# FFN in two column halves of 16 blocks, and the attention's P transposed by transfers instead of TensorE

## The diff under test

1. P of units 12 to 63 is transposed by SyncE's transfers (`p_dma`) from SBUF to a ring of eight units (`pts`), and multiplied by V six half steps behind the scores. Units 0 to 11 stay with TensorE.
2. All 16 row tiles behind the first norm are transposed by transfers.
3. There are no images in DRAM. W1 is loaded straight from its float32 input, cast on the way, block by block, and so is W2.
4. The FFN has two halves of 16 column blocks each: 64 units of h for all 2048 tokens, then 32 output blocks summed over 16 blocks of h; then the same for the other half. The sum of the first half is added to the residual rows, stored to DRAM and loaded again for the second half.
5. The output projection begins two half steps later.

```diff
-WO_HS = [21 + 2 * w for w in range(16)] + [53, 57, 59, 61, 63, 64, 65, 66]
+  + tuple(f"w1_in{i}" for i in range(16)) + tuple(f"w2_in{i}" for i in range(4)) \
+  + tuple(f"zf_in{i}" for i in range(4)) + tuple(f"zf_st{i}" for i in range(4)) + tuple(f"out{i}" for i in range(4))
+
+U_DMA = 12
+WO_HS = [23 + 2 * w for w in range(16)] + [55, 57, 59, 61, 63, 64, 65, 66]
 WO_BY_HS = {i: w for w, i in enumerate(WO_HS)}
 WO_IN_B6 = (20, 22)
 
 LN1_HS = [WO_HS[2 * t + 1] + 1 for t in range(12)]
 LN1_BY_HS = {i: t for t, i in enumerate(LN1_HS)}
-Z1_STEP = {(i + 1) // 2: t for t, i in enumerate(LN1_HS[:11])}
-X1_DMA = 9
-X1_STEP = {(i + 1) // 2 + 1: t for t, i in enumerate(LN1_HS[:X1_DMA])}
+LOADS_BY_HS = {i + 3: t + 6 for t, i in enumerate(LN1_HS) if t + 6 < NT}
+X1_BY_HS = {i + 1: t for t, i in enumerate(LN1_HS)}
...
+def pt_at(u):
+
+    return u % 4, 16 * ((u - U_DMA) // 4 + 1)
...
+    w1h = at("w1h", [128, 16384], BF16, offset=a_wq)
+    h2T = at("h2T", [128, 8192], BF16, offset=a_wq + 32768)
+    h3T = at("h3T", [128, 8192], BF16, offset=a_w2)
+    w2h = at("w2h", [128, 16384], BF16, offset=a_w2 + 32768)
...
-    pts = at("pts", [128, 2048], BF16, offset=a_w2 + 8192)
-    lams = at("lams", [128, 1024], F32, offset=a_w2 + 12288)
+    pts = at("pts", [128, 8192], BF16, offset=a_w2 + 8192)
...
+        for i in range(HS + 1):
+            if i in LN1_BY_HS and LN1_BY_HS[i] < 11:
+                z1_store(e, LN1_BY_HS[i])
+            if U_DMA <= i - 3 < NU:
+                p_dma(e, i - 3)
+            if i in X1_BY_HS and X1_BY_HS[i] < 11:
+                x1_dma(e, X1_BY_HS[i])
...
+        for n in range(3):
+            zf_load(e, n)
+        for n in range(2 * NT - 1):
+            t = n % NT
+            if n < NT:
+                e.wait_ge(sem["z2"], 2 * t + 2)
+                e.dma_start(rows(z1_d, t), zf(t)).then_inc(sem[f"zf_st{t % 4}"], 16)
+            else:
+                for jh in range(2):
+                    e.wait_ge(sem["nrm2"], 2 * t + jh + 1)
+                    e.dma_start(bass.AP(out_d, t * 128 * 1024 + jh * 512, [[1024, 128], [1, 512]]),
+                                zf(t, jh)).then_inc(sem[f"out{t % 4}"], 16)
+            if n + 3 < 2 * NT:
+                zf_load(e, n + 3)
+        e.wait_ge(sem["nrm2"], 31)
+        e.dma_start(bass.AP(out_d, 15 * 128 * 1024, [[1024, 128], [1, 512]]), zf(15, 0)).then_inc(sem["out3"], 16)
         for n in range(4):
             e.wait_ge(sem[f"out{n}"], 128 if n < 3 else 112)
         e.wait_ge(sem["out_l"], 16)
         e.nop()
 
+    def zf_load(e, n):
+        t = n % NT
+        if n < 4:
+            last = (14, 15, 10, 11)[n]
+            if n < 2:
+                e.wait_ge(sem["nrmb"], 3 + n)
+            else:
+                e.wait_ge(sem["nrm"], last + 1)
+            e.wait_ge(sem[f"z_st{SLOT[last]}"], 16 * (TURN[last] + 1))
+        elif n < NT + 4:
+            e.wait_ge(sem[f"zf_st{n % 4}"], 16 * (n // 4))
+        else:
+            e.wait_ge(sem[f"out{n % 4}"], 32 * ((n - NT) // 4))
+        if n < NT:
+            e.wait_ge(sem[f"z_st{SLOT[t]}"], 16 * (TURN[t] + 1))
+        else:
+            e.wait_ge(sem[f"zf_st{t % 4}"], 16 * (t // 4 + 1))
+        e.dma_start(zf(t), rows(z1_d, t)).then_inc(sem[f"zf_in{t % 4}"], 16)
...
+    def p_dma(e, u):
+        b, _ = pt_at(u)
+        e.wait_ge(sem["psc"], u + 1)
+        e.wait_ge(sem["av_mm"], (u - 8) // 2 + 1)
+        e.dma_start_transpose(ap(pts, 8192, 128, 0, (u % 8) * 1024, (128, 8), (1, 128)),
+                              pex[:, (u % 4) * 1024:(u % 4) * 1024 + 1024]).then_inc(sem[f"pt{b}"], 16)
...
-            if 14 <= i < 65:
-                image_dma(e, i - 14)
+            if i >= 50 and not odd and i < 66:
+                w1_load(e, i - 50)
+                w1_load(e, i - 49)
...
+        e.wait_ge(sem["b7_mm"], B7_AT[("wo", 31)])
+        for f in range(16):
+            w2_load(e, f)
+        for f in range(16, 32):
+            w1_load(e, f)
+        e.wait_ge(sem["y_mm"], 32)
+        for f in range(16, 32):
+            w2_load(e, f)
+
+    def w1_load(e, f):
+        if f >= 16:
+            e.wait_ge(sem["h_mm"], 48 + f - 15)
+        elif f % 2:
+            e.wait_ge(sem["b7_mm"], B7_AT[("k", 24 + f // 2)])
+        else:
+            e.wait_ge(sem["b6_mm"], B6_AT[("q", 24 + f // 2)])
+        e.dma_start(w1h[:, w1_place(f):w1_place(f) + 1024],
+                    bass.AP(w1_d, f * 128 * 1024, [[1024, 128], [1, 1024]])).then_inc(sem[f"w1_in{f % 16}"], 16)
+
+    def w2_load(e, f):
+        e.dma_start(w2_at(f, 0, 1024), bass.AP(w2_d, f * 128 * C, [[C, 128], [1, 1024]])).then_inc(
+            sem[f"w2_in{f % 16 // 4}"], 16)
...
-    def image_dma(e, n):
-        if n < 32:
-            fb, cc = divmod(n, 8)
-            e.dma_start(bass.AP(w1img_d, fb * 8192 + cc * 1024, [[32768, 128], [1, 1024]]),
-                        bass.AP(w1_d, cc * 128 * FF + fb * 1024, [[FF, 128], [1, 1024]])).then_inc(sem[f"w1img{fb}"], 16)
-        else:
-            f = n - 20
-            e.dma_start(bass.AP(w2img_d, f * 1024, [[32768, 128], [1, 1024]]),
-                        bass.AP(w2_d, f * 128 * C, [[C, 128], [1, 1024]])).then_inc(sem[f"w2img{f // 4}"], 16)
...
         def av_pair(g):
             n = g // 4
-            e.wait_ge(sem["tr_out"], TR_AT[("t", 2 * g + 1)])
+            if 2 * g < U_DMA:
+                e.wait_ge(sem["tr_out"], TR_AT[("t", 2 * g + 1)])
+            else:
+                for u in (2 * g, 2 * g + 1):
+                    b, v = pt_at(u)
+                    e.wait_ge(sem[f"pt{b}"], v)
...
-                               pts[:, c * 1024 + (hh * 2 + kb) * 256:c * 1024 + (hh * 2 + kb) * 256 + 256],
+                               ap(pts, 8192, 128, 0, (2 * g + c) % 8 * 1024 + hh * 512 + kb * 128, (256, 2), (1, 128)),
...
-        def h_unit(gi, f):
-            n = 32 * gi + f
+        def h_unit(n):
+            half, gi, fa = n // 64, n % 64 // 16, n % 16
+            f = 16 * half + fa
             if n < 4:
 
                 e.wait_ge(sem["ex"], 63 + n // 2)
             else:
                 e.wait_ge(sem["gelu"], n - 3)
-            if gi == 0 and f % 8 == 0:
-                e.wait_ge(sem[f"w1_in{f // 8}"], 16)
-            if f == 0:
-                if gi == 0:
-                    e.wait_ge(sem["x1t0"], 16 * ((X1_DMA + 1) // 2))
-                    e.wait_ge(sem["x1t1"], 16 * (X1_DMA // 2))
-                if gi >= 2:
-                    e.wait_ge(sem["tr_out"], TR_AT[("x1", 4 * gi + 3)])
+            if gi == 0:
+                e.wait_ge(sem[f"w1_in{fa}"], 16 * (half + 1))
+            if n < 64 and fa == 0:
+                e.wait_ge(sem["x1t0"], 32 * (gi + 1))
+                e.wait_ge(sem["x1t1"], 32 * (gi + 1))
             for cc in range(8):
                 o = gi * 4096 + cc * 512
                 i = mm(sc_ps[:, (n % 4) * 512:(n % 4) * 512 + 512], w1_at(f, cc), x1T[:, o:o + 512], cc == 0, cc == 7)
             i.then_inc(sem["h_mm"], 1)
 
-        def y_unit(gi, tt, jh):
-            n = 8 * gi + 2 * tt + jh
+        def y_unit(n):
+            half, t, jh = n // 32, n % 32 // 2, n % 2
+            gi, tt = divmod(t, 4)
             if n >= 4:
                 e.wait_ge(sem["z2"], n - 3)
             elif n == 2:
                 e.wait_ge(sem["rsm"], 2)
-            if n == 31:
+            if n == 63:
                 return y_last()
-            for f in range(32):
-                if n < 2 and f % 4 == 0:
-                    e.wait_ge(sem[f"w2_in{f // 4}"], 64 if f < 12 else 16)
-                if tt == 0 and jh == 0:
-                    e.wait_ge(sem["gelu"], 32 * gi + f + 1)
-                i = mm(y_ps[n % 4], hT[:, f * 512 + tt * 128:f * 512 + tt * 128 + 128], w2_at(f, jh), f == 0, f == 31)
-                if n == 0 and f == 15:
-                    router_back()
+            for fa in range(16):
+                if n % 32 == 0 and fa % 4 == 0:
+                    e.wait_ge(sem[f"w2_in{fa // 4}"], 64 * (half + 1))
+                if tt == 0 and jh == 0 and fa == 0:
+                    e.wait_ge(sem["gelu"], 64 * half + 16 * gi + 16)
+                i = mm(y_ps[n % 4], h_at(gi, fa, tt * 128, 128), w2_at(fa, jh * 512, 512), fa == 0, fa == 15)
...
+            if i in WO_BY_HS:
                 wo_unit(WO_BY_HS[i])
-            if 0 <= u - 2 < NU and (u - 2) % 2 and i < 65 and i != 13:
+            if 0 <= u - 2 < U_DMA and (u - 2) % 2 and i != 13:
                 av_pair((u - 2) // 2)
             if i == 65:
-                p_transpose(61)
-                wo_unit(22)
+                av_pair(29)
+            if i == 66:
                 av_pair(30)
-            if i == 66:
-                wo_unit(23)
-                h_unit(0, 0)
-                p_transpose(62)
+                h_unit(0)
             if i == 67:
-                h_unit(0, 1)
-                p_transpose(63)
-                h_unit(0, 2)
+                for n in range(1, 5):
+                    h_unit(n)
                 av_pair(31)
```

(230 more changed lines are left out.)

68 lines of the change are left out of this document (25 added, 43 removed).

## What the kernel has to compute

```python
qkv = x @ Wqkv.T                                    # x: (8, 2048, 1024)
scores = einsum("bhnqd,bhnkd->bhnqk", qc, kc) * dh**-0.5 * lam[None, :, :, None, :]
attn = softmax(scores)                              # 8 chunks of 256, 16 heads
x = layernorm(x + einsum("bhnqk,bhnkd->bhnqd", attn, vc).reshape(B, T, C) @ Wout.T + bout)
probs = softmax(x @ Wr.T)                           # 8 experts, the last one is used
h = gelu(x @ W1[7] + b1[7])                         # (2048, 4096) on each core
x = layernorm(x + (h @ W2[7] + b2[7]) * probs[..., 7:8])
```

## Baseline

| | |
|---|---|
| time, median of 3 runs (lowest to highest) | 765.63 us (764.28 to 767.76) |
| the profiled execution: its time, span of its slowest core | 766.4 us, 764.8 us |
| spans of the 8 cores | 760.9 to 764.8 us |
| PE busy | 751.2 us, 98% |
| VectorE, ScalarE, GpSimd busy | 44%, 42%, 28% |
| mean granted clock, slowest core | 0.999 |
| moved by the DMA engines | 81.56 MB, mean 107 GB/s |

### Profiler output for the unedited kernel

The page is one execution under the profiler, slowest core; times in us unless marked ns, Lnnn a source line. Parts: engine busy times, 40 slices in busy tenths (PEclk is TensorE's granted clock), DMA queues, the critical chain, the costliest instruction groups (busy, mean ns, idle before and its releaser), DMA issues.

```text
span 764.8 us, 13248 instructions; the slowest of 8 cores (760.9 to 764.8 us)
## 1 busy us (share of the span) xinstructions
PE 751.2 (98%) x4323; PEld 362.4 (47%) x4323; DVE 333.2 (44%) x670; ACT 317.9 (42%) x819; POOL 214.7 (28%) x396
## 2 busy tenths in 40 slices
PE   8999999999999999999899999999999999999996
PEld 3655554555555555444444444444444444444444
DVE  1567677777777676452245200154200354100333
ACT  6676766666666766223300244200333100444010
POOL 9245776677666766320000000000000000000000
PEclk9999999999999999999999999999999999999999
DMA  8999999889867689799712200013100021100121
GB/s 144 168 160 194 164 143 153 131 139 155 151 130 140 123 172 245 199 193 263 261 56 78 88 1 1 1 57 109 55 1 1 1 102 64 56 1 1 39 72 56
DMA packets 38227, 81.56 MB, mean 107 GB/s; under 512 B 12816, under 2 KB 13072, under 8 KB 37008
## 3 DMA queue, kind: packets, MB, share of 16 engines
q0 software_dynamic: 14832, 28.84, 27.9%
q1 hardware_dynamic: 23040, 51.08, 22.9%
q10 hardware_dynamic: 288, 0.79, 0.4%
HBM read 90.39 MB, written 30.41 MB: 158 GB/s over the span
## 4 chain that ended last, share of the span: by engine, by line
PE 88%; DMA 5%; ACT 3%; issue 1%; DVE 1%; POOL 1%; ACTq 0%; DVEq 0%; SPq 0%; POOLq 0%
PE b_ps L426 39%; PE sc_ps L426 29%; PE av_ps L426 9%; PE tr_ps L426 7%; PE tr_ps L602 3%; DMA w2sb<-w2img 3%; DMA wqkvT<-wv 2%; ACT pex L879 2%; DVE nm L984 1%; ACT x1bf L848 1%; PE tr_ps L443 0%; DVE bns L1026 0%; ACT vtok L905 0%; POOL pex L375 0%; POOL xT L310 0%
## 5 line engine op out<-in xcount | busy, mean ns | idle before, releaser
L426 PE MATMUL sc_ps<-x1T,w1r 128*128 128x512 bf16 x768 | 169.0, 379 | 0.0
L874 ACT ACTIVATE hT<-sc_ps,cst_sb 128x512 bf16<-128x512 f32 x128 | 87.6, 687 | 174.0 <-PE sc_ps L426 174.0
L375 POOL TENSOR_SCALAR pex<-pex,rr 128x256 bf16<-128x256 bf16 x256 | 117.3, 472 | 97.0 <-DVE rr L955 96.7
L879 ACT ACTIVATE pex<-sc_ps,nm 128x256 bf16<-128x256 f32 x256 | 118.2, 488 | 37.0 <-DVE nm L984 37.0
L426 PE MATMUL b_ps<-xT,wqkvT 128*128 128x512 bf16 x512 | 121.5, 380 | 0.4 <-ACT vtok L900 0.4
L426 PEld LDWEIGHTS sc_ps<-x1T,w1r 128*128 128x128 bf16 x768 | 74.9, 98 | 88.6
L426 PE MATMUL b_ps<-w2sb,hT 128*128 128x512 bf16 (+1 forms) x512 | 108.4, 372 | 0.0
L1084 DVE SCALAR_TENSOR_TENSOR xres<-bbc,p,xres 128x1024 f32<-128x1024 f32 x16 | 20.5, 1280 | 158.3 <-ACT xres L917 158.3
L984 DVE TENSOR_REDUCE nm<-sc_ps 128x4 f32<-128x1024 f32 x64 | 74.9, 1213 | 10.2 <-PE sc_ps L426 10.2
L426 PEld LDWEIGHTS b_ps<-w2sb,hT 128*128 128x128 bf16 x512 | 50.0, 98 | 57.3
L426 PEld LDWEIGHTS b_ps<-xT,wqkvT 128*128 128x128 bf16 x512 | 46.1, 98 | 54.5 <-issue 9.2
(11 more groups left out here) (108 smaller groups left out, 617.5 us busy)
## 6 DMA issues: line engine op xcount, KB each, us to landing
w1img<-w POOLq DMA_DIRECT2D x32, 256.0 KB, 8.2
xres<-z1d SPq DMA_DIRECT2D x16, 512.0 KB, 3.3
out<-xres SPq DMA_DIRECT2D x31, 256.0 KB, 2.1
w1r<-w1img SPq DMA_DIRECT2D x3, 2048.0 KB, 20.8
xring<-x SPq DMA_DIRECT2D x10, 512.0 KB, 7.8
z1d<-xring SPq DMA_DIRECT2D x10, 512.0 KB, 6.9
w2img<-w POOLq DMA_DIRECT2D x20, 256.0 KB, 4.8
w2sb<-w2img SPq DMA_DIRECT2D x5, 1024.0 KB, 20.3
```

Of the source, the lines that this page charges most:

```text
L375: k = e.tensor_scalar(q, q, rr[:, (u % 2) * 4 + j:(u % 2) * 4 + j + 1], 1.0, ALU.mult, ALU.mult)
L426: return e.matmul(out, lhsT, rhs, start=start, stop=stop, skip_group_check=True)
L874: e.activation(hT[:, f * 512:f * 512 + 512], sc_ps[:, (n % 4) * 512:(n % 4) * 512 + 512], AF.Gelu, bias=cst[:, f:f + 1], scale=1.0).then_i ...
L879: return e.activation(pex[:, (u % 4) * 1024 + j * 256:(u % 4) * 1024 + j * 256 + 256], sc_ps[:, (u % 2) * 1024 + j * 256:(u % 2) * 1024 + ...
```

## Measured

Slower: a run takes 1.1% more time than it did.

The changed kernel took 775.23 us (median of 4; before in the same call 766.69 us). The ratio is 1.011, with a 95% interval of 1.0084 to 1.0137: slower by 1.1%. One of the four executions of each kernel was a slow one (789.72 and 899.15 us), which counts in these medians but not in the ratio. The profiled execution took 774.2 us; its slowest core spans 772.6 us, while the other seven span 755.5 to 762.6 us. Before, the cores lay within 4 us of each other.

A forecast was written before the change was run, and what follows sets the result against it. TensorE was taken to bound every stage, so its removed work is gained: 765.6 - 36.0 (transposes) - 1 (W2) + 10 (6 for exponentials, 4 for late transfers) = 738.6 us; predicted 738 us, range 725 to 760.

The forecast's parts named there:

- the queue of transfers: Attention and where it meets the FFN: a few transfers of P, landing in 3.1 to 12.8 us, come late; 4 us back.
- a queue that cannot keep up: Transfers of P: each holds the queue 1 us too long, 52 us back, near 782 us; slower overall had chance 0.11.
- The saving of TensorE: Attention and first norm: 31.7 us from transposes of P and 4.3 us from the norm's, together 36.0 us gained.
- The score loop: Attention: about half of the 26 pairs wait some 0.5 us for the exponentials, 6 us back.
- The FFN in two halves: FFN: matmuls stay; the halves add VectorE additions and transfers where both have room.
- waiting for W2: FFN: about 1 us less of waiting for the loads of W2.

## Review

### Why the prediction was wrong

The prediction was 738 us, 27 us faster; the kernel took 775.23 us against 766.69, 1.1% slower.

**Main cause: the loads of W1 collide with the transfers of P.** P is the result of the softmax, which the changed kernel transposes by transfers that SyncE issues, one for each half step. From half step 50 to 65 of 68 it also loads 16 blocks of W1, 512 KB of float32 each, issued by GpSimd. With the start of these loads the transfers of P became late on every core: their median from issue to landing was 3.3 to 4.2 us before 226 us and 5.6 to 8.2 us behind it, the worst 6.0 to 7.9 us before and 9.2 to 22.1 us behind. On the slowest core the exponentials waited 12.8 us for the slot that a late transfer still read, and TensorE, idle for 13.7 us, then had a mean granted clock of 0.57 of its 2.4 GHz over 10 us. On the others the product of P and V waited 2.1 to 9.5 us in all. The stall differs from core to core and the slowest core sets the time: one core spanned 772.6 us, the others 755.5 to 762.6. With only two of these 16 blocks loaded there, the kernel took 755.73 us and all cores lay between 749.6 and 753.5 us. By the ratios to the kernel before (1.011 and 0.9843) that is 0.0267 of 766.7 us, 20.5 us. The Trainium skill, "DMA: Bandwidth & Descriptors", section "Issuing engines are not separate DMA queues", says that transfers started by any engine end up on the same 16 DMA engines and interleave. The traces agree with it: with most of W1's loads gone the DMA share fell from 1.33 to 0.57 in the stretch of 250 to 260 us, and TensorE waited for no transfer of P. Two things were not separated: whether the time is lost in the DMA engines or in the memory behind them, and whether it needs two loads at a time, as they were issued, or only their number.

**The step that failed** is that on the queue of transfers. The prediction took landings of 3.1 to 12.8 us from the kernel before, said that a few transfers would come late, in the attention and where it meets the FFN, and gave that 4 us; the late transfers cost 20.5 us. It reasoned that the images (bf16 copies of the weights that the kernel before wrote to DRAM beside the attention) now leave the DMA engines. It missed that the direct loads bring the same traffic back in these 16 half steps: the images too were one block of 512 KB of float32 for each half step, over 52 of them, but they ran beside the transposing transfers of only nine row tiles, and the matmuls of the attention waited for none of those. The landings of up to 12.8 us had themselves been measured beside the images. The prediction did name a queue that cannot keep up as its strongest way to fail, with near 782 us, but as a steady loss in each of 52 units; that did not happen, so that this number is close to 775 us is luck. From 100 to 214 us the transfers held up no matmul. The loss was a burst in one place.

**The saving of TensorE was overstated.** The prediction took 36.0 us for 472 transposes from the busy sums of their rows, 76 ns each. But the rows of neighbouring matmuls overlap: a row of a transpose is 219 ns long. The distance of one pair of units (two heads of one chunk each) to the next fell from 9.01 to 8.14 us when its 16 transposes went, 54 ns each, and from 9.01 to 8.22 us where 14 of 16 were merely left out of the kernel before, 56 ns each. For the 416 transposes of P and the 56 of the norm that is about 26 us. The Trainium skill, "TensorE: Matmul & The Clock Gate", section "Wait — 56ns, not 53.3ns?", gives 55.6 ns from start to start for 128 columns at the full clock, and these pairs agree. With both causes of waiting removed the kernel took 743.77 us, 23.8 us less than before: this is what the change is worth when nothing stands in its way.

**The score loop was named, but given half its size.** The next scores cannot start before the maxima and exponentials of the scores ahead are done. The prediction expected waits for them in half of the pairs, 6 us in all. It read the loop as the 7.6 us from the start of the maxima to the next scores, with the scores on top; but in that pair the maxima began 1.40 us after the scores, and the two make 9.0 us, the pace that TensorE set, so the row did not show how long the loop is by itself. In the changed kernel each second pair took 9.34 us instead of 8.14, since the norm's residual sum and statistics go ahead of the row maxima on VectorE and its normalised rows (1.28 us) stand among the exponentials. With these pieces moved behind the maxima and the exponentials, every pair took 8.11 us. That was worth 12.0 us with W1's loads cut (755.73 to 743.77 us) and, by the ratios of 1.011 and 0.9986, 9.5 us with them in place. The pieces were moved together, so their shares are not known. Two things hid the loop before, as the traces have it. TensorE's own work filled 9.01 us, just long enough; only in every fourth pair, of 9.36 us, it waited 0.27 us for a copy of v that stands behind the exponentials on ScalarE. And in a pair with a norm the maxima began 1.40 us after the scores, now 1.96 us, since the product with V no longer stands between the output projection and the scores, where it gave VectorE time for the norm. The loop takes part of the gain even without any transfer added: with 364 transposes merely left out, the kernel before gained 10.0 us (ratio 0.9870) where 55 ns each make 20 us.

**What held.** The FFN in two halves costs nothing visible: from the last score pair to the end core 0 took 478.2 us before and 474.5 us with both causes removed. That stretch also lost some 83 transposes, about 4.6 us at 55 ns, so the rest of it is within 1 us of what it was, with the second reading of the residual rows, the doubled additions and the direct loads beside the matmuls. The prediction had about 1 us less of waiting for W2: TensorE waited 1.9 us for it on core 0 before, and in the changed kernel on no core for a load of the FFN.

**The sum.** Removing the transposes and the rest of the change, free of both waits: -23.8 us. The norm in the loop: +12.0 us. The late transfers: +20.5 us. That makes +8.7 us, and the ratio of 1.011 is +8.4 us. The three terms are steps from one measured kernel to the next, so that they add up is no test of them; taken in the other order the norm is worth 9.5 us and the late transfers 23.4 us (from a ratio of 0.9986 to 0.9681). Against the prediction, the late transfers cost 16.5 us more than the 4 us given, the loop 6.0 us more than its 6 us, and the change without both gained 13.2 us less than the 37.0 us forecast (36.0 for the transposes, 1 for W2).

### What to carry to other kernels

Before work is taken off the busiest engine, walk the next loop (here scores, maxima, exponentials, scores) and write down its length beside the engine's, from the work in it and not from the distance of its ends, which the busiest engine may set; the gain ends where they meet, and small work of other stages that stands inside that loop should go behind it first. Price removed instructions by how far apart repeated steps start, not by the sum of their rows. When transfers become part of a chain, list every bulk load that runs beside them: their worst landing on the worst core counts, not the median. Loads that did no harm while nothing waited for their neighbours can do it now. Keeping them away helped here; a kernel that loads the same blocks at another pace was not run.

### What the runs showed of the hardware

- A transposing transfer of 256 KB moves in small packets: 59 more of them raised the packets under 512 B from 12,816 to 75,488, about 1,060 each, so some 250 B a packet by this estimate.
- Beside loads of 512 KB that are cast on the way, such transfers landed late: the median of a core rose from 3.3 to 4.2 us to 5.6 to 8.2 us, and the worst on any core from 7.9 to 22.1 us. From 250 to 270 us the slowest core had a share of 1.33 in flight and moved 81 GB/s; with 14 of the 16 loads cut the same core moved 157 and 80 GB/s in the two halves of that stretch, with shares of 0.57 and 0.49.
- The issue of such a transfer took SyncE 1.23 us at least and 9.16 us at worst; the stores and loads that stand behind it in SyncE's program wait that long too.
- A stall costs twice: when TensorE had run no matmul for 13.7 us the granted clock was 0.57 on average over 270 to 280 us, and the 32 matmuls from 275.4 us on took 8.57 us where they take 7.03 us at the full clock.
